# Attention scores for two heads at a time on the row halves of TensorE, with batches prepared inside the rings

### What does this kernel compute?

```python
q = (x @ wq.T + bq).reshape(b, h, t, d)      # k, v alike: h = 16, t = 512, d = 8
scores = jnp.einsum('bhqd,bhkd->bhqk', q, k) / np.float32(np.sqrt(d))
p = jax.nn.softmax(scores, axis=-1)
o = jnp.einsum('bhqk,bhkd->bhqd', p, v)
o = o.transpose(0, 2, 1, 3).reshape(b, t, m) @ wo.T + bo
x = _layernorm(x + o)
x = _layernorm(x + relu(x @ W1[1] + b1[1]) @ W2[1] + b2[1])
```

### Which lines change?

Two heads, 8 apart, lie on partitions 0 to 50 and 64 to 114 of the same slot; their score products, of 48 rows (before: 93 rows, of which 48 hold data, with zeros and ones between), go to two banks of one tile, and one maximum covers both banks. The transposed products (51 rows; before 96) go to a ring of three banks: a tile of two banks and a tile of one in turn, each with one exponential. The mi_ps bank is gone: the matmuls of the tails, and the projections of batches 1 to 3, take turns in the two rings. Only batch 0 is prepared in front. The maxima's rows go from `m_rows` straight into the slots, without DRAM. GpSimd copies the slots from the fourth pair on, and splits q and k of batches 1 to 3. All loops are unrolled. A pair's transposed products run 12 steps behind its scores.

```diff
-        st_ps = ps("st_ps", [128, 2, 2, T])
-        s_ps = ps("s_ps", [128, 2, T])
-        o_ps = ps("o_ps", [128, T])
-        mi_ps = ps("mi_ps", [128, T])
+        s_ps = ps("s_ps", [128, 2, 2, T])
+        x_ps = ps("x_ps", [128, 2, T])
+        y_ps = ps("y_ps", [128, T])
+        o_ps = ps("o_ps", [128, T])
...
+def prep_at(b):
+    return 32 * (b - 1) + 2
+def value_at(g, kt):
+    return 8 * g + LAG + (6 + 2 * kt if g < NG - 1 else 6 + kt)
...
+            def maximum(step):
+                n = S_AT["max", step]
+                pair, qt = divmod(step, 4)
+                dve.wait_ge(s_ready, n + 1)
+                if pair >= 2 and qt == 0:
+                    dve.wait_ge(split_step, 4 * (pair - 2) + 4)
+                dve.tensor_reduce(neg_max[:, pair % 2, :, qt], s_ps[:, n % 2], AX.X, ALU.max, negate=True).then_inc(s_taken, 1)
...
+            def exp_tile(n, h, count):
+                act.wait_ge(e_ready, n + 1)
...
+                src = y_ps[:].unsqueeze(1) if E_BANK[n] else x_ps[:, 0:count]
+                act.activation(probs[:, h0:h0 + count], src, ACT.Exp).then_inc(e_taken, 1)
...
+            def copy_slot(pair):
+                b = pair // PAIRS
+                if pair % PAIRS == 0:
+                    pool.wait_ge(q_in[b], 32)
+                    pool.wait_ge(k_in[b], 32)
+                if pair >= RING:
+                    pool.wait_ge(e_ready, EXP_OF[8 * (pair - RING) + 7] + 1)
+                pool.tensor_copy(slot(q_slot, pair), landed(q_land, pair)).then_inc(q_slots, 1)
+                pool.tensor_copy(slot(k_slot, pair), landed(k_land, pair)).then_inc(k_slots, 1)
...
+                for u in range(2):
+                    rows = slice(64 * u, 64 * u + KP)
+                    ins = pe.matmul(s_ps[:, n % 2, u], q_slot[rows, pair % RING, 128 * qt:128 * qt + 128], k_slot[rows, pair % RING],
...
+            def score_t(n, h, count):
+                e_free(n)
+                for i in range(count):
+                    pair, kt, u = (h + i) // 8, (h + i) % 8 // 2, (h + i) % 2
+                    if (h + i) % 8 == 0:
+                        pe.wait_ge(rows_in[pair % 4], ROWS_IN * (pair // 4 + 1))
+                    rows = slice(64 * u, 64 * u + KX)
+                    ins = pe.matmul(y_ps[:] if E_BANK[n] else x_ps[:, i], k_slot[rows, pair % RING, 128 * kt:128 * kt + 128],
+                                    q_slot[rows, pair % RING], start=True, stop=True)
+                ins.then_inc(e_ready, 1)
...
+            for t in range(END):
...
+                if t in V_AT:
+                    project_v(V_AT[t])
+                if t in TURN_AT:
+                    turn_y(TURN_AT[t])
+                if t in PROJ_AT:
+                    project(PROJ_AT[t])
+                if t in FFN_AT:
+                    ffn_out(FFN_AT[t])
+                if 2 <= t < STEPS:
+                    score(t)
...
+                for n, h, count in EXP_TILES[t]:
+                    score_t(n, h, count)
+                if t in XT_AT:
+                    turn_x(XT_AT[t])
+                if t in QK_AT:
+                    project_qk(QK_AT[t])
...
+                if t in VALUES_AT:
+                    values(*VALUES_AT[t])
```

More of the change, by code:

```diff
@@ new lines, in tail_at @@
+def tail_at(b):
+    return value_at(4 * b + 3, 3)
+END = value_at(NG - 1, 3) + 1
+XT_AT = {prep_at(b): b for b in range(1, B)}
+QK_AT = {prep_at(b) + 2: b for b in range(1, B)}
+V_AT = {prep_at(b) + 4: b for b in range(1, B)}
+VALUES_AT = {value_at(g, kt): (g, kt) for g in range(NG) for kt in range(4)}
+TURN_AT = {turn_at(o): o for o in range(2 * B - 1)}
+AT_AT = {tail_at(b) + 6: b for b in range(LAST)}
+PROJ_AT = {tail_at(b) + 8: b for b in range(LAST)}
+X1T_AT = {tail_at(b) + 17: b for b in range(LAST)}
@@ new lines, with score_ring, exp_ring, take @@
+HID_AT = {tail_at(b) + 19: b for b in range(LAST)}
+FFN_AT = {tail_at(b) + 21: b for b in range(LAST)}
+def score_ring():
+    at = {}
+    for t in range(END):
+        for name, times in (("v", V_AT), ("yT", TURN_AT), ("proj", PROJ_AT), ("ffn", FFN_AT)):
+            if t in times:
+                at[name, times[t]] = len(at)
+        if t < STEPS:
+            at["max", t] = len(at)
+    return at
+def exp_ring():
+    tiles, at, place_of, bank, before, pending = {}, {}, {}, [], [], []
+    def take(which):
+        before.append(max((i for i, k in enumerate(bank) if k == which), default=-1))
+        bank.append(which)
+        return len(bank) - 1
+    for t in range(END):
+        tiles[t] = []
+        step = t - LAG
+        if 0 <= step < STEPS:
+            pending += [2 * step, 2 * step + 1]
+        while pending:
+            which = 1 - bank[-1] if bank else 0
+            if which == 0 and len(pending) == 1 and step < STEPS - 1:
+                break
+            count = 1 if which or pending[0] % (8 * PRING) == 8 * PRING - 1 else min(2, len(pending))
+            n = take(which)
+            tiles[t].append((n, pending[0], count))
+            for h in pending[:count]:
+                place_of[h] = n
+            pending = pending[count:]
+        for name, times, which in (("xT", XT_AT, None), ("qk", QK_AT, 0), ("aT", AT_AT, None), ("x1T", X1T_AT, None), ("hid", HID_AT, 0)):
+            if t in times:
+                at[name, times[t]] = take(which if which is not None else 1 - bank[-1] if bank else 0)
+    return tiles, at, place_of, bank, before
@@ new lines, in read_v, with rows_to_slot @@
+            def read_v(b):
+                sp.wait_ge(v_out[b], 16)
+                if b >= 2:
+                    sp.wait_ge(v_slots, 4 * (b - 1))
+                for cl in range(4):
+                    src = v_dram[b].rearrange("(h r) m -> r h m", r=R)[:, :, 32 * cl:32 * cl + 32]
+                    sp.dma_start(v_all[32 * cl:32 * cl + 32, b % 2], src).then_inc(v_in[b], 16)
+            def rows_to_slot(pair):
+                sp.wait_ge(rows_ready, pair + 1)
+                for u in range(2):
+                    row = q_slot[64 * u + KP:64 * u + KX, pair % RING].rearrange("k (t c r) -> k t c r", t=4, c=4)
+                    for cl in range(4):
+                        p0 = 32 * cl + 12 * u
+                        sp.dma_start(row[:, :, cl], m_rows[p0:p0 + 12, pair % 2]).then_inc(rows_in[pair % 4], 16)
@@ new lines, in store, with prepare @@
+            def store(b):
+                sp.wait_ge(ln_done, 2 * b + 2)
+                sp.dma_start(out[b].rearrange("(t p) m -> p t m", p=128), x2[:]).then_inc(x2_free, 16)
+            def prepare(b, step):
+                if step == 7:
+                    write_v(b)
+                elif step == 11:
+                    read_v(b)
+                    write_part("q", b, 1)
+                elif step == 15:
+                    write_part("q", b, 2)
+                    write_part("q", b, 3)
+                elif step == 18:
+                    write_part("k", b, 1)
+                    write_part("k", b, 2)
+                    write_part("k", b, 3)
+                    read_q(b, 0, HALF, q_in[b])
+                elif step == 21:
+                    read_k(b, 0, HALF, k_in[b])
@@ L234, in _ @@
+            for name, part in (("q", 1), ("k", 1), ("q", 2), ("k", 2), ("q", 3), ("k", 3)):
+                write_part(name, 0, part)
+            read_q(0, 0, 2 * R, first_in)
+            read_k(0, 0, 2 * R, first_in)
+            write_v(0)
+            read_q(0, 2 * R, HALF, q_in[0])
+            read_k(0, 2 * R, HALF, k_in[0])
+            read_v(0)
             sp.dma_start(w1_sb[:], w1[E_SEL]).then_inc(ld_ffn, 16)
@@ L296, in store @@
[L296 to L327, removed]
+            load_x(2)
@@ L328, in _ @@
+            load_x(3)
+            for t in range(END):
+                for b in range(1, B):
+                    prepare(b, t - prep_at(b))
+                if t % 4 == 2 and 6 <= t < STEPS + 6:
+                    rows_to_slot(t // 4 - 1)
+                for b in range(LAST):
+                    if t == tail_at(b) + 28:
+                        store(b)
+            if tail_at(LAST - 1) + 28 >= END:
+                store(LAST - 1)
             for t in range(TILES):
-                sp.wait_ge(ln_done, 2 * B - 2 + TILES + t + 1)
@@ L456, in _ @@
-            batch(0, True, False)
-            for b in range(2, B):
-                pool.wait_ge(qk_in[b], 32)
-                pool.wait_ge(v_in[b], 64)
-            with pool.Fori(1, B - 1) as b:
-                batch(b, False, False)
-            batch(B - 1, False, True)
-            inv_std(2 * B - 2)
-            add_b2(2 * B - 2, TILES)
-            inv_std(2 * B - 1)
+            pool.wait_ge(k0_ok, 1)
+            split(0, kf, k_parts, k_res, k_split)
+            fill_v(0)
+            add_bo(0)
@@ new lines, in _ @@
+            pool.wait_ge(v_zero, 9)
+            for g in range(4):
+                copy_v(g)
+            for t in range(END):
+                if t % 4 == 0 and 4 <= t < STEPS + 4:
+                    split_max(t // 4 - 1)
```

(204 more changed lines are left out.)

869 lines of the change are left out of this document (344 added, 525 removed).

### What did one profiled run look like?

How to read it: one execution, slowest core, us unless ns; L and a number is a source line. 1 busy time by engine, 2 the same in 40 slices (tenths; PEclk the granted TensorE clock), 3 DMA queues, 4 the chain that set the end, 5 groups by cost and what they waited for, 6 DMA issues and landing times.

```text
span 302.6 us, 5216 instructions
## 1 busy us (share of the span) xinstructions
PE 262.8 (87%) x1654; PEld 94.2 (31%) x1654; DVE 210.9 (70%) x385; ACT 196.5 (65%) x237; POOL 102.9 (34%) x198
## 2 busy tenths in 40 slices
PE   3983887949989998999899989989998999998490
PEld 2650111212223323423343234323432332342350
DVE  6898997734877887797659877967697886120414
ACT  3691932624887888777777786877587767867130
POOL 8777145140040330417050804350526106004111
PEclk9996555885999999999999999999999999999757
DMA  5689949969695000000000100000001000001001
GB/s 134 200 218 211 321 137 157 203 172 147 90 145 64 3 0 5 1 5 3 4 3 4 36 2 3 0 3 0 3 0 39 2 3 2 3 1 37 0 0 35
DMA packets 35271, 18.14 MB, mean 60 GB/s; under 512 B 15444, under 2 KB 35156, under 8 KB 35252
## 3 DMA queue, kind: packets, MB, share of 16 engines
q1 hardware_dynamic: 34820, 17.71, 29.0%
q10 hardware_dynamic: 432, 0.20, 0.2%
HBM read 9.31 MB, written 8.59 MB: 59 GB/s over the span
## 4 chain that ended last, share of the span: by engine, by line
PE 69%; DVE 15%; issue 7%; ACT 3%; DMA 1%; SPq 1%; POOL 1%; POOLq 0%; DVEq 0%; ACTq 0%
PE o_ps L849 22%; PE s_ps L826 18%; PE st_ps L835 17%; DVE neg_max L737 5%; DVE neg_max L641 2%; ACT y_raw L549 2%; PE mi_ps L892 2%; PE mi_ps L898 2%; PE mi_ps L866 2%; DMA bias_bc<-in_L_ffn_b 1%; DVE q_parts L621 1%; PE s_ps L988 1%; PE mi_ps L878 1%; DVE probs L619 1%; DVE bv_perm L610 1%
## 5 line engine op out<-in xcount | busy, mean ns | idle before, releaser
L523 ACT ACTIVATE probs<-st_ps 128x1024 f32<-128x1024 f32 x128 | 131.0, 1024 | 70.2 <-PE st_ps L835 68.7
L641 DVE TENSOR_REDUCE neg_max<-s_ps 128x1 f32<-128x512 f32 x224 | 147.3, 684 | 34.0 <-PE s_ps L826 33.2
L826 PE MATMUL s_ps<-k_slot,q_slot 93*128 93x512 bf16 x224 | 88.9, 400 | 8.7 <-issue 4.4
L849 PE MATMUL o_ps<-probs,v_slot 128*32 128x256 f32 (+1 forms) x896 | 79.9, 430 | 4.2 <-ACT y_raw L549 4.1
L835 PE MATMUL st_ps<-q_slot,k_slot 96*128 96x512 bf16 x256 | 79.8, 395 | 0.0
L826 PEld LDWEIGHTS s_ps<-k_slot,q_slot 93*128 93x128 bf16 x224 | 21.8, 97 | 74.3 <-DVE neg_max L641 51.5
L385 POOL CAST m_src<-neg_max 128x16 bf16<-128x16 f32 x16 | 3.1, 196 | 88.9 <-DVE neg_max L641 81.8
L849 PEld LDWEIGHTS o_ps<-probs,v_slot 128*32 128x32 f32 x896 | 17.9, 109 | 49.5 <-issue 40.9
L835 PEld LDWEIGHTS st_ps<-q_slot,k_slot 96*128 96x128 bf16 x256 | 25.0, 101 | 21.0 <-issue 7.9
L529 ACT COPY k_slot<-qk_all 48x512 bf16 (+1 forms) x48 | 28.9, 603 | 0.0
L399 POOL COPY q_slot<-qk_all 48x512 bf16 (+1 forms) x48 | 27.2, 606 | 0.8 <-issue 0.7
(11 more groups left out here) (109 smaller groups left out, 226.1 us busy)
## 6 DMA issues: line engine op xcount, KB each, us to landing
qk_all<-q_dram SPq DMA_DIRECT2D x3, 768.0 KB, 8.2
qk_all<-k_dram SPq DMA_DIRECT2D x3, 768.0 KB, 13.1
q_dram<-q_parts SPq DMA_DIRECT2D x4, 384.0 KB, 4.4
k_dram<-k_parts SPq DMA_DIRECT2D x4, 384.0 KB, 3.3
q_dram<-q_parts SPq DMA_DIRECT2D x12, 128.0 KB, 3.1
x_nat<-in_L_attn_x SPq DMA_DIRECT2D x4, 256.0 KB, 4.0
k_dram<-k_parts SPq DMA_DIRECT2D x4, 256.0 KB, 3.0
v_dram<-v_nat SPq DMA_DIRECT2D x4, 256.0 KB, 4.3
```

The costliest lines, as they stand in the source:

```text
L523: act.activation(probs[:, kt, 2 * p:2 * p + 2], st_ps[:, p], ACT.Exp).then_inc(exp_done, 1)
L641: dve.tensor_reduce(neg_max[:, q, m // 8, m % 8:m % 8 + 1], s_ps[:, m % 2], AX.X, ALU.max, negate=True)\
L826: pe.matmul(s_ps[:, m % 2], q_slot[0:KS, q, j, 128 * qt:128 * qt + 128], k_slot[0:KS, q, j], start=True, stop=True).then_inc(scores_ready, 1)
L849: ins = pe.matmul(o_ps[32 * j:32 * j + 32, n0:n1], v_slot[:, q, j, kt], probs[:, kt, j, n0:n1], start=opens, stop=closes)
```

### How fast was the old version?

| what | us |
|---|---|
| measured time, median of 3 (lowest, highest) | 307.37 (306.42, 308.45) |
| span of the profiled execution | 302.6 |
| busy: PE / DVE / ACT / POOL | 262.8 / 210.9 / 196.5 / 102.9 |
| DVE maxima of scores, one bank each (L641, 224 of 684 ns) | 147.3 |
| all of DVE but the maxima of L641 and L737 | 44.8 |
| PE scores (L826, 224, mean 400 ns) | 88.9 |
| ACT copies of one 512-element slot (L529, 48 of 603 ns) | 28.9 |
| granted TensorE clock, 30 to 60 us / 95 to 280 us | 0.57 / 1.00 |

### What happened to the run time?

The changed kernel takes 346.11 us (median of four runs, 343.61 to 350.55) against 307.56 us before: 1.130 times as long, with a 95% interval of 1.119 to 1.140. The time was forecast at 262 us. The span of the profiled execution is 343.7 us.

What follows compares the result with a forecast made beforehand. VectorE was expected to become the bound. Front 25, steps 196, drain 15 and end 23 us sum to 259; about 4 us between span and measured time gives 263. Predicted: 262 us, 8 times in 10 between 243 and 288.

Steps and rivals of the forecast that it cites:

- the 128 steps: Rings, first score to last maximum: forecast at 1.53 us a step, 196 us in all, with VectorE as the bound.
- the first score: In front of the rings: forecast to come at 25 us, against 26.98 us before the change.
- semaphore bubbles and a short stall where a new batch's slots arrive late: Allowance for waits in the rings, raising VectorE's 1.45 us a step to 1.53.
- The row halves: TensorE's two row halves really work at once: four products' 0.85 us a step falls to about 0.43.
- The maximum over two banks: VectorE in the rings: 1.22 us each, against 2 x 0.68 before; 128 make 156 us.
- The end: Stretch from 279.59 us to the span's 302.6 before the change: forecast to stay 23 us.
- The drain: Last 14 steps after the rings: forecast to cost about 15 us at ScalarE's pace.
- the time beyond the span: Difference between the profiled span and the measured time: forecast at about 4 us.
- Row halves in sequence and a clock at 0.57: Strongest way to be slower: 2.25 us a step, time near 355 us; slower in any way had chance 0.08.
- the value product: TensorE's work in a step: 0.64 us at most, within a need of near 1.1 us a step.
- halves in sequence at the full clock: TensorE's row halves run one after another without a lower clock: about 290 us, called still faster; no separate chance.

### Why was the prediction wrong?

**Main cause.** The preparation of batches 1 to 3 (projections, splits, writes to DRAM and reads back) was moved from the front into the rings, the stretch in which scores, maxima and exponentials of successive pairs of heads overlap. There it costs 68 us: with it left out (those batches reusing batch 0's q, k and v) the kernel takes 277.7 us, with it 346.1. That run lies 29 us below the 306.7 of the kernel before beside it, but this is not what the rest of the change gains, for the kernel before does the work that this run leaves out. The pace of the rings compares better: before, from 95 to 253.7 us, with the transfers of the preparation done, 89 steps took 1.78 us each; in the changed kernel without preparation the 128 steps took 1.65 each. In front the move saved little: the first score came at 21.4 us instead of 27.0, and the first transposed product at 45.9 instead of 48.5.

**How the 68 us arise.** Not from one wait. The clearest one is a stop of GpSimd, once for each of batches 1 to 3 and up to 24.8 us long, a chain over three engines in fixed order. SyncE issues the next batch's writes and reads between small copies of maxima rows that hold its queue for 5.9 us a pair, so k lands late. GpSimd comes to the copy of the first slot of that batch ten steps before it is needed and stands until k is there, with the split of the next maxima behind it. VectorE then lacks that split, and with it the maxima, the scores and the exponentials stop. From one pair's maxima to the next, the three intervals that hold such a stop make 60.0 us after the change and 20.3 without preparation, so 40 of the 68 us lie there; the other 28 intervals share 26 us. Taking the stops alone away (the slots filled from batch 0's data, all other work in place) gained 29 us: TensorE then waited 4.5 us at the next place, for rows that stand behind the preparation in the same queue.

**The step that failed.** The forecast took the 128 steps as VectorE's work, 186 us, plus 0.08 us a step, about 10 us in all, for "semaphore bubbles and a short stall where a new batch's slots arrive late". The work was even less, 168.4 us in the steps; the waits were not 10 us but 109, and 45 without preparation. So the stall was foreseen but its price never worked out, and it is the term that failed: its three intervals alone lost 40 us. SyncE had no term in the sum at all, though the trace of before has a row for it:

```profile
100.40 1.53 SPq L290 DMA_DIRECT2D m_dram<-m_rows  x4
```

Four row writes took 1.53 us of the queue for four heads, and the change issues eight copies for two heads, which at that price would be 3.1 us a pair and measured 5.9, with the next batch's traffic between them. A sum over busy times, with each engine's total below VectorE's, says nothing of three engines that wait for one another in program order.

**What held.** The row halves do work at once (two products in 0.39 us instead of 0.60). The maximum over two banks took 1.21 us, and where nothing interrupts, four steps take 4.87 us, the maxima back to back. The end was right within 2 us. The drain was put at 15 us and took 23.3. Without preparation the 128 steps took 210.8 us against the 196 forecast: the steps and the drain are 23 us over the sum in that run, and the first score, the end and the time beyond the span 8 us under it, which makes the 16 us by which its 277.7 lies above the 262 us forecast. How much of the steps' 15 us the output projection, the layer norms and the feed-forward layer cost was not separated there.

**The way to be slower that was named.** Row halves in sequence and a clock at 0.57 would have given about 355 us, close to the measured time, by a mechanism that was not there; the closeness is luck. Its step of (0.85 + 0.43) / 0.57 also has only 0.43 us for all but the four score products, where the forecast put the value product alone at up to 0.64; with that it is 2.61 us and the time about 400. For the 290 us of halves in sequence at the full clock no sum is given. The granted clock did fall, to 0.82 over the steps; without preparation it was 0.89 over the same steps, though that run leaves TensorE's scores as they are. So at least a part of the fall came with the preparation and its waits. What the lower clock added to the 68 us was not measured apart.

**Issue of small copies.** The eight row copies are a cost mainly beside the preparation: sending the rows through DRAM gains 18 us with it and about 5 without (one run, little clear of the spread). The Trainium skill, under "DMA: Bandwidth & Descriptors", Issuing engines are not separate DMA queues, calls the sequencer's time to start a transfer usually small relative to the transfer. Here it was 0.74 us for a copy of 0.8 KB, 5.9 us for a pair's eight, and TensorE could go on about 1.1 us after the last of them had left the queue (at 61.0 us after 59.9); so it was not small here, and the measurement decides.

**What stays open.** How the 26 us outside the three stops divide between the preparation's matmuls in the rings, GpSimd's splits, the queue and the clock was not separated. Nor was it tried whether an order with the next batch's transfers ahead of the rows, and GpSimd's slot copies later, would keep the gain with all work in place.

### What carries over to other kernels?

Before work is moved from a front into a pipeline, look whether every in-order queue that it passes, the DMA-issuing one too, has a gap at that place; add up the issue time of each queue for one period, not only the busy time of the compute engines. An instruction that may wait for a transfer should not stand in an engine's order ahead of work that the pipeline needs soon: here a copy that stood ten steps ahead of its need stopped the split behind it for up to 24.8 us. When one wait is removed and less comes back than it held, look at what waits at the next place, and test the common source of the waits as well: single edits gained 7 to 29 us here, leaving the preparation out gained 68.

### What did the runs show of the hardware?

After a stop TensorE goes on at the lower level of its clock. In the changed kernel it stood idle for 13.7 us, and then (its timeline):

```profile
87.48 0.61 PE L825 MATMUL s_ps<-k_slot,q_slot 48*128 48x512 bf16 x2 [13.71 <-DVE neg_max L681]
...
88.88 1.93 PE L853 MATMUL o_ps<-probs,v_slot 128*32 128x512 f32 x8
...
91.98 0.38 PE L836 MATMUL y_ps<-q_slot,k_slot 51*128 51x512 bf16 x1
92.28 1.06 PE L853 MATMUL o_ps<-probs,v_slot 128*32 128x512 f32 x8
```

A score pair took 0.61 us instead of 0.39 and a value group 1.93 instead of 1.06, until about 92 us. The granted clock was 0.51 from 87 to 92 us, the level of 1.2 GHz, and 1.00 from 92 to 97. From 21.4 to 37.0 us, where TensorE was busy for 9.0 of 15.6 us, it was 0.50.

Copies of 0.8 KB from one place in SBUF to another held the queue for 0.74 us each, about twice the 0.38 us of the 3 KB writes to DRAM of the kernel before. And a small write issued behind a bulk read can land late: in the run with the rows through DRAM four writes of rows, issued within 1.52 us, had landed only 6.6 us after the first was issued, with reads of 768 KB issued just ahead of them, where the same writes took about 2.5 us in stretches without such a read (99.13 to 101.62 us).
